# Routing by replaced logits, slots counted in a bank, and scores gathered with the rows

### What is the reference?

```python
x1 = layernorm(x + attention(x))                     # (4096, 512)
scores = softmax(x1 @ gate_w.T)                      # 64 experts
topk_w, topk_idx = top_k(scores, 6)
# each expert has 128 slots, filled in the order of the tokens; what is over is dropped
buf_tok[e, pos], buf_w[e, pos] = token, score
gx = x1[buf_tok]                                     # (64, 128, 512)
g, u = split(gx @ gate_up_proj[e])
eo = ((silu(g) * u) @ down_proj[e]) * buf_w
routed = zeros.at[buf_tok].add(eo)
out = layernorm(x1 + routed + shared_expert(x1))
```

### What was edited?

The logits are copied to SBUF by ScalarE. VectorE takes the eight largest logits, overwrites the last two with a number that occurs nowhere, and replaces the six in a copy (match_replace); where copy and logits differ the expert was chosen. The bank that counts begins at 2^19 minus the expert's number and falls by 64 for each earlier choice, so that the eight largest of (chosen times bank) give the slot numbers. All 64 scores of a token are stored behind its x1 row in DRAM and come with the gather; the table holds tokens alone. There are 3 buffers for down-projection weights where there were 4, and 5 for gathered rows where there were 4; a gather waits until the output that used its buffer is scaled.

```diff
-    NG, ND, NXG = 4, 4, 4
+    NG, ND, NXG, AHEAD = 4, 3, 5, 3
-    x1_dram = nc.dram_tensor("x1_rows", (T, D), F32, kind="Internal").ap()
+    x1_dram = nc.dram_tensor("x1_rows", (T, D + E), F32, kind="Internal").ap()
-    table_dram = nc.dram_tensor("slot_table", (SLOTS, 2), U32, kind="Internal").ap()
+    table_dram = nc.dram_tensor("slot_table", (SLOTS, 1), U32, kind="Internal").ap()
 # sync, in step
+                if before_tile is not None:
+                    sp.wait_ge(score_done, i + 1)
+                    sp.dma_start(x1_dram[i * P:(i + 1) * P, D:D + E], score[i % 2][:, :]).then_inc(score_out[i % 2], 16)
 # scalar, in step
-                    act.wait_ge(top_done, i + 1)
-                    act.copy(pairs[:, i, :, 1].bitcast(F32), top_v[:, 0:TOP_K]).then_inc(weight_done, 1)
+                    act.wait_ge(r_sum_done, i + 1)
+                    act.activation(score[i % 2][:, :], e_route[:, :], ACT.Copy, scale=r_sum[:, 0:1]).then_inc(score_done, 1)
...
+                    act.wait_ge(score_mm, tile + 1)
+                    act.copy(logits[:, 0:E], small_ps[:, 0:E]).then_inc(logits_done, 1)
+                    act.wait_ge(top_done, tile + 1)
+                    act.activation(neg_max[:, :], top_v[:, 0:1], ACT.Copy, scale=-1.0).then_inc(neg_max_done, 1)
-                    act.activation(e_route[:, :], small_ps[:, 0:E], ACT.Exp, bias=neg_max[:, 0:1],
+                    act.activation(e_route[:, :], logits[:, 0:E], ACT.Exp, bias=neg_max[:, 0:1],
 # scalar, scale_rows
-                act.activation(eo[eo_slot[e]][:, :], eo_ps[:, :], ACT.Copy, scale=table_sb[:, e, 1:2].bitcast(F32)).then_inc(eo_done, 1)
+                act.activation(eo[eo_slot[e]][:, :], eo_ps[:, :], ACT.Copy, scale=xg[e % NXG][:, D + e:D + e + 1]).then_inc(eo_done, 1)
 # vector, in step
-                    dve.reciprocal(r_sum[:, :], e_sum[:, :]).then_inc(chose_step, 1)
-                    dve.tensor_scalar(score[:, :], e_route[:, :], r_sum[:, 0:1], None, ALU.mult).then_inc(chose, 1)
-                    dve.max(top_v[:, :], score[:, :]).then_inc(top_done, 1)
-                    dve.max_index(top_i[:, :], top_v[:, :], score[:, :]).then_inc(chose_step, 1)
-                    dve.tensor_copy(top_if[:, :], top_i[:, 0:TOP_K]).then_inc(chose_step, 1)
-                    dve.tensor_tensor(chosen[i % 2][:, :, :], expert_no[:, :].unsqueeze(1).to_broadcast([P, TOP_K, E]),
-                                      top_if[:, :].unsqueeze(2).to_broadcast([P, TOP_K, E]), ALU.is_equal).then_inc(chose_step, 1)
-                    dve.tensor_reduce(any_choice[i % 2][:, :], chosen[i % 2][:, :, :].rearrange("p k e -> p e k"),
-                                      AX.X, ALU.max).then_inc(any_done, 1)
+                    dve.memset(top_v[:, TOP_K:8], LOWEST).then_inc(six_kept, 1)
+                    dve.match_replace(out=replaced[:, :], in_to_replace=top_v[:, :], in_values=logits[:, :],
+                                      imm_value=HIGHEST).then_inc(six_replaced, 1)
+                    dve.tensor_tensor(any_choice[i % 2][:, :], logits[:, 0:E], replaced[:, 0:E], ALU.not_equal).then_inc(any_done, 1)
+                    dve.wait_ge(e_route_done, i + 1)
+                    dve.reciprocal(r_sum[:, :], e_sum[:, :]).then_inc(r_sum_done, 1)
...
-                    dve.tensor_tensor(placed[:, :, :], chosen[i % 2][:, :, :],
-                                      count_ps[:, 0:E].unsqueeze(1).to_broadcast([P, TOP_K, E]), ALU.mult).then_inc(placed_done, 1)
-                    dve.tensor_reduce(place[:, :], placed[:, :, :], AX.X, ALU.add).then_inc(place_done, 1)
-                    dve.scalar_tensor_tensor(out=slot_of[:, i, :], in0=place[:, :], scalar=float(E), in1=top_if[:, :],
-                                             op0=ALU.mult, op1=ALU.add).then_inc(slot_done, 1)
+                    dve.tensor_tensor(before_end[:, :], any_choice[i % 2][:, :], count_ps[:, 0:E], ALU.mult).then_inc(placed_done, 1)
+                    dve.max(nearest[:, :], before_end[:, :]).then_inc(nearest_done, 1)
+                    dve.tensor_scalar(slot_of[:, i, :], nearest[:, 0:TOP_K], -1.0, float(BIG), ALU.mult, ALU.add).then_inc(slot_done, 1)
...
-                    dve.wait_ge(score_mm, tile + 1)
-                    dve.tensor_reduce(neg_max[:, :], small_ps[:, 0:E], AX.X, ALU.max, negate=True).then_inc(neg_max_done, 1)
+                    dve.wait_ge(logits_done, tile + 1)
+                    dve.max(top_v[:, :], logits[:, 0:E]).then_inc(top_done, 1)
 # gpsimd
-                            table_dram, bass.IndirectOffsetOnAxis(slot_of[:, i, k:k + 1], 0), pairs[:, i, k, :], None,
+                            table_dram, bass.IndirectOffsetOnAxis(slot_of[:, i, k:k + 1], 0), tokens[:, i:i + 1], None,
...
             def gather(e):
                 if e >= NXG:
-                    pool.wait_ge(xgt_mm, e - NXG + 1)
+                    pool.wait_ge(eo_done, e - NXG + 1)
...
-            for e in range(NXG - 1):
+            for e in range(AHEAD):
                 gather(e)
             for e in range(NE):
-                if e + NXG - 1 < NE:
-                    gather(e + NXG - 1)
+                if e + AHEAD < NE:
+                    gather(e + AHEAD)
                 if e >= 2:
                     add_rows(e - 2)
 # tensor
-                    pe.matmul(count_ps[:, 0:E], before[:, :], any_choice[i % 2][:, :], start=i == 0, stop=True,
+                    if i == 0:
+                        pe.matmul(count_ps[:, 0:E], ones[:, :], big_no[:, :], start=True, stop=False)
+                        pe.matmul(count_ps[:, 0:E], ones[:, :], expert_no[:, :], start=False, stop=False)
+                    pe.matmul(count_ps[:, 0:E], before[:, :], any_choice[i % 2][:, :], start=False, stop=True,
                               skip_group_check=i > 0).then_inc(before_mm, 1)
```

More of the change, by code:

```diff
@@ L19 @@
 CAP = 128
+BIG = 1 << 19
+LOWEST, HIGHEST = -3.0e38, 3.0e38
 EPS_NORM = 1e-5
@@ L76, in build @@
     minus_half = both.place("minus_half", [P, 1])
-    table_sb = both.place("table_sb", [P, E, 2], U32)
+    table_sb = both.place("table_sb", [P, E], U32)
     stats = both.place("stats", [P, 6])
@@ L119, in build @@
     rden_lo = att.place("rden_lo", [HEADS, BT], F32R)
+    logits = att.place("logits", [P, E + 2])
+    replaced = att.place("replaced", [P, E + 2])
     neg_max = att.place("neg_max", [P, 1])
@@ L123, in build @@
     r_sum = att.place("r_sum", [P, 1])
-    score = att.place("score", [P, E])
+    score = [att.place(f"score{i}", [P, E]) for i in range(2)]
     top_v = att.place("top_v", [P, 8])
-    top_i = att.place("top_i", [P, 8], U32)
-    top_if = att.place("top_if", [P, TOP_K])
-    chosen = [att.place(f"chosen{i}", [P, TOP_K, E], BF16) for i in range(2)]
     any_choice = [att.place(f"any_choice{i}", [P, E], BF16) for i in range(2)]
-    placed = att.place("placed", [P, TOP_K, E])
-    place = att.place("place", [P, TOP_K])
+    big_no = att.place("big_no", [P, E], BF16)
+    before_end = att.place("before_end", [P, E])
+    nearest = att.place("nearest", [P, 8])
     kept_from = att.at
@@ L136, in build @@
     slot_of = att.place("slot_of", [P, NT, TOP_K], U32)
-    pairs = att.place("pairs", [P, NT, TOP_K, 2], U32)
+    tokens = att.place("tokens", [P, NT], U32)
     zeros = att.place("zeros", [P, P])
@@ L174, in build @@
     wdn_buf += [late.place(f"wdn{i}", [IH, 2, D]) for i in range(2, ND)]
-    xg = [late.place(f"xg{i}", [P, D]) for i in range(NXG - 1)]
-    xg.append(Map(nc, x_at + 4 * half - 4 * D, x_at + 4 * half).place(f"xg{NXG - 1}", [P, D]))
+    xg = [late.place(f"xg{i}", [P, D + E]) for i in range(NXG - 1)]
     xgt_hi = [late.place(f"xgt_hi{i}", [P, KC, P], F32R) for i in range(2)]
@@ L179, in build @@
     eo = [Map(nc, x_at + 2 * half - 4 * D, x_at + 2 * half).place("eo0", [P, D]),
-          Map(nc, xs_at + 4 * BT, xs_at + 8 * BT).place("eo1", [P, D]), late.place("eo2", [P, D])]
+          Map(nc, xs_at + 4 * BT, xs_at + 8 * BT).place("eo1", [P, D]),
+          Map(nc, x_at + 4 * half - 4 * D, x_at + 4 * half).place("eo2", [P, D])]
     tanh_e = late.place("tanh_e", [P, I])
@@ L188, in build @@
     wgu_hi = [late.place(f"wgu_hi{i}", [P, KC, GU], F32R) for i in range(2)]
+    xg.append(late.place(f"xg{NXG - 1}", [P, D + E]))
     fin_end = late.at
@@ L300, in build @@
         stage_in, x_in, xres_in = sems("stage_in", NJ), sems("x_in", 2), sems("xres_in", 2)
-        x1_out, acc_out, x1t_out = sems("x1_out", NJ), sems("acc_out", NJ), sems("x1t_out", 2)
+        x1_out, acc_out, x1t_out, score_out = sems("x1_out", NJ), sems("acc_out", NJ), sems("x1t_out", 2), sems("score_out", 2)
         scattered = sem("scattered")
@@ L304, in build @@
         zeroed, fin_merged = sem("zeroed"), sems("fin_merged", FINS)
-        x1t_in, fin_in, fin_out = sem("x1t_in"), sems("fin_in", FINS), sems("fin_out", NJ // 2 * FINS)
+        x1t_in, fin_in, fin_out = sem("x1t_in"), sems("fin_in", FINS), sem("fin_out")
```

(114 more changed lines are left out.)

18 lines of the change are left out of this document (6 added, 12 removed).

### What does the profiler show before the change?

One profiled execution on the slowest core, in us unless ns is written; L12 is line 12 of the kernel. 1 busy time (PEld: TensorE's weight loads), 2 busy tenths in 40 slices (PEclk: granted clock), 3 DMA queues, 4 the chain that ended last, 5 costly groups with the idle time before them and its releaser, 6 DMA issues.

```text
span 1082.3 us, 15005 instructions
## 1 busy us (share of the span) xinstructions
PE 987.3 (91%) x4608; PEld 769.4 (71%) x4608; DVE 764.3 (71%) x1255; ACT 472.4 (44%) x901; POOL 606.7 (56%) x605
## 2 busy tenths in 40 slices
PE   6899999998999989889999799999999999999563
PEld 4777777686867768667788687767777677777442
DVE  5976888979888896976667546556656566652775
ACT  4422433333243322332333356656765566752333
POOL 3324367767776775766456434545555455642675
PEclk9999999999999999989999899999999999999776
DMA  5352521434143143316314469999999999988996
GB/s 162 98 175 78 166 59 60 137 98 137 41 139 95 60 137 108 117 30 205 108 60 146 139 191 324 308 307 312 322 315 324 312 312 311 321 247 219 291 262 190
DMA packets 112063, 200.89 MB, mean 186 GB/s; under 512 B 14576, under 2 KB 54768, under 8 KB 110960
## 3 DMA queue, kind: packets, MB, share of 16 engines
q1 hardware_dynamic: 87280, 157.84, 44.0%
q0 software_dynamic: 24704, 42.10, 18.1%
HBM read 140.97 MB, written 58.98 MB: 185 GB/s over the span
## 4 chain that ended last, share of the span: by engine, by line
PE 57%; DMA 16%; DVE 14%; issue 8%; POOL 2%; ACT 2%; SPq 0%; DVEq 0%; POOLq 0%; ACTq 0%
PE bank L1291 53%; DMA acc_rows<-eo,table_sb 9%; DMA fin<-acc_rows 5%; DVE att_lo L855 3%; PE bank L1451 2%; DVE phi_q L1040 1%; DVE run_k L1007 1%; PE bank L1409 1%; DVE wqkv_lo L839 1%; DVE kv L1027 1%; PE bank L1488 1%; DMA xg<-x_rows,table_sb 1%; DVE stats L862 1%; DVE num L875 1%; ACT eo L768 1%
## 5 line engine op out<-in xcount | busy, mean ns | idle before, releaser
L1224 POOL DMA_INDIRECT slot_table<-pairs,slot_of x192 | 203.8, 1061 | 64.3 <-issue 53.4
L1255 POOL DMA_INDIRECT acc_rows<-eo,table_sb x64 | 108.5, 1696 | 157.3 <-ACT eo L768 120.6
L1291 PE MATMUL bank<-x_hi,wqkv_hi 128*128 128x512 f32 x384 | 158.6, 413 | 11.5 <-DVE wqkv_lo L839 11.5
L1291 PE MATMUL bank<-x_lo,wqkv_hi 128*128 128x512 f32 x384 | 152.0, 396 | 0.0
L1291 PE MATMUL bank<-x_hi,wqkv_lo 128*128 128x512 f32 x384 | 151.5, 394 | 0.0
L1093 DVE TENSOR_TENSOR wgu_lo<-wgu,wgu_hi 128x1536 fp32r<-128x1536 f32 x64 | 112.4, 1758 | 49.2 <-ACT wgu_hi L762 49.2
L1291 PE MATMUL bank<-wdn,hid_et 96*128 96x512 f32 x256 | 123.9, 607 | 9.9 <-ACT hid_et L805 9.9
L1215 POOL TENSOR_TENSOR num<-phi_q,run_kv 128x512 f32<-128x512 f32 x32 | 58.0, 1811 | 109.8 <-DVE phi_q L1040 109.8
L1291 PEld LDWEIGHTS bank<-x_hi,wqkv_hi 128*128 128x128 f32 x384 | 73.2, 191 | 37.4 <-DVE wqkv_lo L839 13.2
L762 ACT CAST wgu_hi<-wgu 128x1536 fp32r<-128x1536 f32 x64 | 94.5, 1478 | 6.7 <-DMA wgu<-w_gu 6.7
L1247 POOL DMA_INDIRECT xg<-x_rows,table_sb x64 | 77.6, 1212 | 34.6 <-issue 18.4
(11 more groups left out here) (142 smaller groups left out, 2352.4 us busy)
## 6 DMA issues: line engine op xcount, KB each, us to landing
wgu<-w_gu SPq DMA_DIRECT2D x64, 768.0 KB, 8.2
wdn<-w_down SPq DMA_DIRECT2D x64, 384.0 KB, 8.4
xres<-x SPq DMA_DIRECT2D x32, 256.0 KB, 3.6
acc_rows<-zeros SPq DMA_DIRECT2D x8, 1024.0 KB, 6.6
x_turned<-x1t SPq DMA_DIRECT2D x32, 256.0 KB, 3.2
x_rows<-x SPq DMA_DIRECT2D x32, 256.0 KB, 3.4
acc_rows<-x SPq DMA_DIRECT2D x32, 256.0 KB, 3.4
x1t_stage<-x_turned SPq DMA_DIRECT2D x8, 1024.0 KB
```

What stands on the lines that cost most here:

```text
L1224: pool.indirect_dma_start(table_dram, bass.IndirectOffsetOnAxis(slot_of[:, i, k:k + 1], 0), pairs[:, i, k, :], None, bounds_check=SLOTS - ...
L1255: pool.indirect_dma_start(acc_dram[e % 2], bass.IndirectOffsetOnAxis(table_sb[:, e, 0:1], 0), eo[eo_slot[e]][:, :], None, bounds_check=T - ...
L1291: mm = pe.matmul(out_ap, a, b, start=first and i == 0, stop=final and i == len(products) - 1)
```

### What were the times without the change?

| What | Value |
|---|---|
| Time, median of 3 runs | 1087.05 us (1086.86 to 1087.93) |
| The profiled execution's own time, and its span | 1083.99 us, 1082.3 us |
| TensorE matmul (PE) busy | 987.3 us, 91% |
| VectorE (DVE), ScalarE (ACT), GpSimd (POOL) busy | 764.3, 472.4, 606.7 us |
| VectorE's routing instructions, 100 to 580 us, 30 tiles (the sum of L961 to L979, L1012 to L1017 and L1063) | 125.9 us |
| GpSimd's scatters into the table, 192 | 203.8 us |
| Gather of one expert's rows, from issue to landing, median | 9.0 us |
| Weights of one expert | 768 and 384 KB |

### What was expected?

TensorE was taken as the bound, waiting on VectorE in the attention blocks, with DMA full too in the expert stage. Gains of 13 us in waits and 3 us of clock, less 3 us lost, gave 13 us: 1074 us, range 1060 to 1086.

### Faster or slower?

The kernel now needs 0.84% more time.

| What | Before | After |
|---|---|---|
| Median of 14 runs each | 1087.55 us | 1100.66 us |
| Ratio, 95% interval | | 1.0084 (1.0054 to 1.0114) |
| The profiled execution's own time, and its span | 1083.99, 1082.3 us | 1101.98, 1100.1 us |
| VectorE busy | 764.3 us | 684.8 us |
| TensorE turns (transposes) the first gathered rows at | 617.3 us | 608.9 us |

The kernel got slower by 0.84%, some 9 us; the medians lie 13 us apart, since the ratio compares the means of the fast runs and leaves out the changed kernel's three slowest (1105.67 us and more). The two profiled spans lie 17.8 us apart, and split like this: the experts start 8.4 us earlier and take 23 us longer, and what follows the last turned row takes 115.0 us where it took 111.7.

What follows compares the result with a forecast made beforehand.

Steps and rivals of the forecast that it cites:

- Wider rows, later gathers and one buffer fewer cost 3 us: Expert stage, TensorE and DMA both full: wider rows, later-released gathers and one down-projection buffer fewer lose 3 us together.
- Gathers are released later: Expert stage: gathers wait for the scaled output; counted within the 3 us lost, without a size of its own.
- TensorE would wait less once VectorE's routing is short: 13 us, and 3 us of clock: Attention blocks, 110 to 530 us: shorter VectorE routing saves TensorE 13 us, plus 3 us for the granted clock of 0.97.
- VectorE's relief: Routing beside the attention blocks: 2.5 us a tile leave VectorE, some 75 us over 30 tiles.
- The wait for any_choice: Attention blocks: TensorE's 7.5 us wait on VectorE for any_choice should nearly vanish.
- The wait for placed: Attention blocks: TensorE's 3.3 us wait on VectorE for placed should nearly vanish.
- that for att_lo: Attention blocks: of TensorE's 13.2 us wait for att_lo about a third, 4 us, goes; its chain through ScalarE stays.
- All three waits are its lag: Attention blocks: TensorE's waits for att_lo, any_choice and placed, 24 us, are VectorE lagging behind as it works in order.
- If slower, then since the experts wait for DMA: 1096 us: Expert stage waits for DMA, 6.6 us transfer and some 10 us stalls, VectorE's freed time off the path; slower: 0.15.
- Wider rows: at most 6.6 us for 2.1 MB: Expert stage: rows of 2304 bytes for 2048 add 2.1 MB, 6.6 us if DMA set the pace throughout.
- One down-projection buffer fewer: Expert stage: one down-projection buffer goes, a shorter weight lead; counted within the 3 us lost.

### Why was the prediction wrong?

The prediction was 1074 us: 16 us won in the attention blocks, 3 us lost in the expert stage. Measured were 1100.66 us, 0.84% slower than before.

The main cause of the measured outcome is the gather's new release. Because the score now comes in the gathered buffer, a gather must wait until the output that uses the buffer is scaled, and it was issued ahead of the accumulating store of that same output. Putting only this wait into the kernel before, with nothing else changed, cost 2.1% (1109.7 us against 1086.09). Taking only it back out of the changed kernel, with the scaling by the score left out, gave 1080.16 us, 0.6% faster than before.

Point by point:

- *Wider rows, later gathers and one buffer fewer cost 3 us.* This is the step that failed: from the first to the last gathered rows that TensorE turns, the time rose from 353 to 376 us, 23 us and not 3. The forecast priced "Gathers are released later" together with the bytes, as a small loss on a full DMA. It did not ask what the gather would stand ahead of in GpSimd's order. A ring ran through GpSimd: ScalarE scales an output, GpSimd issues the accumulating store, and when that has landed ScalarE may scale the output two experts on. A gather released by the same event as that store puts its 1.04 us of issue and 0.3 us of gap between scaling and store, once a round. Where ScalarE waited for a store, the time from scaled output to store grew from 0.84 to 2.05 us and the round only from 11.20 to 11.67 us, as the stores landed sooner. TensorE, which does the same 1631 matmuls, stood still 22.0 us where it had been 9.1, and was busy 354.2 us where it had been 344.2, at a granted clock of 0.96 for 0.98.
- *TensorE would wait less once VectorE's routing is short: 13 us, and 3 us of clock.* VectorE's relief came as forecast, 79.5 us less busy for 75. With rows of the old width and early gathers, the scaling by the score left out, so that little but the routing was new, the kernel took 1074.24 us against 1088.45, 1.4% or 14 us less (1.0 to 1.8%). That this is near 16 is in part luck, as TensorE's waits from 110 to 530 us fell by 6.5 us only, from 25.7 to 19.2, and the granted clock there was 0.97 before and after. The wait for any_choice, 7.5 us, went as forecast. The wait for placed was to vanish and stayed (3.3, then 3.9 us, now for before_end), and that for att_lo grew from 13.2 to 15.3 us. The rest of the gain lies outside these waits: the first gathered rows were turned at 603.7 to 610.1 us in the five traces with the new routing and at 616.8 to 618.7 in the three with the old, 10.6 us earlier by the means.
- *"All three waits are its lag."* This was wrong for att_lo: VectorE's load fell from 49.93 to 42.84 us in 60, and the wait stayed. All six of these waits, before and after, end on an att_lo that took 1.75 to 1.80 us instead of 0.69, begun some 0.56 us into a GpSimd product (num). The shorter routing did not move that meeting.
- *If slower, then since the experts wait for DMA: 1096 us.* The number came near, the path was another. TensorE waited 0.6 us for gathered rows between 615 and 1000 us and 22.2 us for ScalarE (9.9 before), which stood waiting for the store. The DMA rate fell from 319 to 309 GB/s between 750 and 850 us. The time round the ring set the pace; how much of a store's 8.8 us to land is due to DMA engines that were busy throughout (share 1.03) was not separated.
- *Wider rows: at most 6.6 us for 2.1 MB.* The size fits, but is not clear of noise: with early gathers 1080.16 us wide and 1074.24 narrow, intervals that touch.
- *One down-projection buffer fewer.* No loss is seen: TensorE waited 0.6 us in all for those weights with the gathers released early and the rows wide, and the kernel with three buffers was the fastest run here. It was not tried alone.

What stays open: three small memsets on GpSimd ahead of each store, in the kernel before, held the store up by 0.9 to 1.1 us, where the late gather held it up by 1.2 to 1.6, and cost 0.65%, a third of what the late gather costs. And with the store issued first, gathers still late, the kernel took 1089.8 us: TensorE then waited 21.4 us for rows. A late gather costs in either order; what it costs beyond the store's delay was not measured.

### What carries over to other kernels?

When a change makes a buffer live longer, look up what frees it, what else that event releases, and in what order one engine issues both. Work moved ahead of a transfer that a ring of buffers runs through costs each time round, even if it takes one microsecond and the engine is half idle (GpSimd was busy 49 of 100 us here). A value that is carried in a gathered row ties the row's buffer to the last reader of the value: copying the one column that is needed out of it early is worth trying here (not tried), since the release alone was worth 16 to 20 us.

### What did the runs show of the hardware?

A VectorE instruction over 6 elements took longer than the GpSimd subtraction over 512 elements beside it. In the changed kernel slot_of takes 170 ns at the least and 557 on average; one of them, from VectorE's timeline:

```profile
402.01 1.81 DVE L1028 TENSOR_SCALAR slot_of<-nearest 128x6 uint32<-128x6 f32 x1
```

and what GpSimd did meanwhile:

```profile
401.49 0.97 POOL L1240 DMA_INDIRECT slot_table<-tokens,slot_of  x1 [0.30 <-issue]
402.47 1.31 POOL L1223 TENSOR_TENSOR x_lo<-x_stage,x_hi 128x512 fp32r<-128x512 f32 x1
```

slot_of ended at 403.82 us, just after x_lo at 403.78, and so did each of the seven that took 0.65 us or more, within 0.05 us of an x_lo. The Trainium skill's page "SBUF — State Buffer", under "Who interferes with whom", says that VectorE and GpSimd share a pair of ports as an exclusive lock, which a tensor_scalar can need, and that the later one waits until the earlier is through. The common ends agree with it. The order agrees less plainly: in five of the seven, this one among them, slot_of's record starts before that of x_lo, while GpSimd was still issuing a scatter.

The same GpSimd subtraction met another instruction before the change. There the scan run_kv, 1.28 us otherwise, took 1.2 to 1.6 us longer every second time from 125 to 390 us, about as long as the x_lo beside it lasted; with one of 4.76 us beside a longer subtraction (su_lo) its mean was 1950 ns; first VectorE's timeline of the kernel before, then GpSimd's:

```profile
249.71 1.28 DVE L1032 TENSOR_TENSOR_SCAN run_kv<-decay,state,kv 128x512 f32<-128x512 f32 x1
264.04 2.54 DVE L1032 TENSOR_TENSOR_SCAN run_kv<-decay,state,kv 128x512 f32<-128x512 f32 x1
```

```profile
264.20 1.30 POOL L1206 TENSOR_TENSOR x_lo<-x_stage,x_hi 128x512 fp32r<-128x512 f32 x1
```

After the change every run_kv between 100 and 580 us takes 1284 ns on average, while phi_q went from 828 to 1120 ns and slot_of is as shown. In the changed kernel's trace nine of the ten phi_q that took over 1.1 us ran beside x_lo and one beside su_lo. So the shorter routing moved the meeting from one instruction to others.
